# Expert answers returned by token number: indirect stores by GpSimd and plain loads instead of indirect gathers

**Profiler page.** How to read it: one execution, slowest core, us unless ns; L and a number is a source line. 1 busy time by engine, 2 the same in 40 slices (tenths; PEclk the granted TensorE clock), 3 DMA queues, 4 the chain that set the end, 5 groups by cost and what they waited for, 6 DMA issues and landing times. The chain is left out here.

```text
span 906.9 us, 12740 instructions
## 1 busy us (share of the span) xinstructions
PE 730.4 (81%) x4048; PEld 496.6 (55%) x4049; DVE 521.7 (58%) x979; ACT 350.5 (39%) x666; POOL 364.2 (40%) x276
## 2 busy tenths in 40 slices
PE   7699999997999958999971648887878877534958
PEld 5577777775656625666550534554555553212548
DVE  1555555555331103433332377998898898975884
ACT  1233333332422113233211336665655663204973
POOL 0122222220034800000018637788788788530634
PEclk9799999997899969999995668998999897755965
DMA  9980000000001162111102222012202102000002
GB/s 253 397 347 0 0 0 0 0 1 0 1 8 36 33 146 70 40 42 46 46 29 41 45 84 83 12 72 83 82 0 83 83 1 82 0 1 0 0 10 73
DMA packets 35366, 52.83 MB, mean 58 GB/s; under 512 B 18101, under 2 KB 30297, under 8 KB 32985
## 3 DMA queue, kind: packets, MB, share of 16 engines
q1 hardware_dynamic: 19977, 48.55, 15.5%
q0 software_dynamic: 15360, 3.92, 2.3%
HBM read 42.66 MB, written 9.59 MB: 58 GB/s over the span
## 5 line engine op out<-in xcount | busy, mean ns | idle before, releaser
L485 POOL TENSOR_TENSOR arena<-arena 128x904 f32<-128x904 f32 x64 | 125.0, 1953 | 68.3 <-DVE arena L1245 57.2
L1245 DVE TENSOR_TENSOR_SCAN arena<-ps,arena 128x452 f32<-128x452 f32 x128 | 133.6, 1085 | 6.7 <-ACT ps L760 2.1
L760 ACT ACTIVATE ps<-arena,sh_w 128x448 f32<-128x448 f32 x128 | 80.6, 635 | 103.4 <-DVE arena L1245 102.3
L1721 PE MATMUL ps<-arena,const 128*128 128x452 f32 x112 | 68.6, 701 | 34.2 <-POOL arena L489 34.2
L1545 PE MATMUL ps<-arena,work 128*128 x176 | 85.8, 613 | 0.3 <-issue 0.3
L1235 DVE TENSOR_TENSOR arena<-arena,ps 128x904 f32<-128x904 f32 x64 | 69.3, 1083 | 19.2 <-PE ps L1708 19.0
L427 POOL TENSOR_TENSOR xT<-work 128x452 f32<-128x452 f32 x16 | 15.1, 943 | 155.4 <-DVE work L879 155.4
L518 POOL DMA_INDIRECT slots_in<-xn,slot x16 | 38.0, 2375 | 75.0 <-issue 75.0
L489 POOL TENSOR_TENSOR arena<-arena 128x452 f32<-128x452 f32 x56 | 64.1, 1145 | 4.4
L523 POOL MEMSET arena<- 128x464 f32 x1 | 0.5, 485 | 154.3 <-PE ps L1557 154.3
L1030 DVE TENSOR_TENSOR work<-ps,work 128x512 f32<-128x512 f32 x22 | 15.2, 692 | 63.9 <-PE ps L1545 63.9
(11 more groups left out here) (248 smaller groups left out, 1505.9 us busy)
## 6 DMA issues: line engine op xcount, KB each, us to landing
arena<-c_rows SPq DMA_DIRECT2D x8, 1808.0 KB, 6.5
arena<-in_ex_w SPq DMA_DIRECT2D x8, 1536.0 KB, 20.9
slots_in<-work SPq DMA_DIRECT2D x1, 2816.0 KB, 18.4
work<-slots_in SPq DMA_DIRECT2D x22, 128.0 KB, 2.1
slots_out<-work SPq DMA_DIRECT2D x22, 128.0 KB, 1.7
out<-resid SPq DMA_DIRECT2D x8, 224.0 KB
arena<-in_patches SPq DMA_DIRECT2D x3, 576.0 KB, 6.0
sh_w<-in_sh_w SPq DMA_DIRECT2D x1, 1536.0 KB, 11.7
```

The costliest lines, as they stand in the source:

```text
L485: pool.tensor_tensor(read[kp], state[kp], c_all[par][:, 2 * c:2 * c + 2, :].unsqueeze(2).broadcast_to([P, 2, KT, N]), ALU.mult)\
L760: act.activation(decay_ps(n)[:, :, 1:], delta[par].rearrange("p k (b s) -> p (k b) s", b=GB)[:, :, 1:], ACT.Exp, scale=a_neg[:, 2 * c + n: ...
L1245: dve.tensor_tensor_scan(state[kp][:, n].rearrange("p k s -> p (k s)"), decay_ps(n).rearrange("p q s -> p (q s)"), drive[kp][:, n].rearran ...
L1721: pe.matmul(ps[:, 6, 0:KT * N], ident, read[kp][:, 0].rearrange("p k s -> p (k s)"), start=False, stop=False, skip_group_check=True).then_ ...
```

**Old kernel.**

| | before |
|---|---|
| median of 3 runs | 910.02 us (906.89 to 910.08) |
| profiled execution | 908.66 us, span 906.9 us |
| TensorE matmul busy | 730.4 us (81%) |
| VectorE busy | 521.7 us (58%) |
| ScalarE busy | 350.5 us (39%) |
| GpSimd busy | 364.2 us (40%) |
| scatter to slots, L518 (GpSimd) | 16, 38.0 us |
| gather of answers, L527 (GpSimd) | 16, 38.1 us |

**Computes.**

```python
h = h + _L0_attn_ref(_layernorm(h), ...)
h = h + _L0_ffn_ref(_layernorm(h), ...)      # the experts
h = h + _L1_attn_ref(_layernorm(h), ...)     # convolution, scan over 16 states
h = h + _L1_ffn_ref(_layernorm(h), ...)

def _L0_ffn_ref(x, up, gate, down, router, w_up_s, w_gate_s, w_down_s):
    x_ = x.reshape(b * t, c)
    idx = jnp.argmax(x_ @ router.T, axis=-1)             # one expert per token
    onehot = jax.nn.one_hot(idx, router.shape[0], dtype=x.dtype)
    u = jnp.einsum('bc,ehc->ebh', x_, up)
    g = jnp.einsum('bc,ehc->ebh', x_, gate)
    ye = jnp.einsum('ebh,ech->ebc', silu(g) * u, down)
    y = jnp.einsum('ebc,be->bc', ye, onehot)
    ys = silu(x_ @ w_gate_s.T) * (x_ @ w_up_s.T) @ w_down_s.T
    return (y + ys).reshape(b, t, c)
```

**Change tried.** Every row that is scattered to the slots gets a 257th element, the number of its token. The buffer of slots is zeroed as before, but its 257th column starts with a number from 1,808 on that stands for "nobody", one per partition. When a tile is loaded, GpSimd turns that column into integer row numbers (three small operations; padding rows get rows of their own behind the tokens). GpSimd stores each finished tile by an indirect DMA to the rows of its tokens, where the sync queue made a plain store by slot. The 16 gathers are gone; the sync queue loads the answers with eight plain DMAs. A tile's load now waits for GpSimd's reading of the numbers of the tile before in its buffer, and no longer stands behind a store in the queue. The token buffer in SBUF has rows of 257 elements, and VectorE fills in the numbers once, early in the kernel.

```diff
-        xg = [pl.take((D,)) for _ in range(2)]
+        xg_named = [pl.take((D + 1,)) for _ in range(2)]
+        xg = [t[:, 0:D] for t in xg_named]
...
-        slots_in = nc.dram_tensor("slots_in", (SLOTS, D), F32).ap()
-        slots_out = nc.dram_tensor("slots_out", (SLOTS, D), F32).ap()
+        slots_in = nc.dram_tensor("slots_in", (SLOTS, D + 1), F32).ap()
+        answers_e = nc.dram_tensor("answers_e", (T + SLOTS, D), F32).ap()
...
             def load_tile(j, par, first):
                 if not first:
                     sp.wait_ge(xgT_ps, j - 1)
-                sp.dma_start(xg[par], slots_in[bass.ds(j * ETILE, ETILE), :]).then_inc(xg_in[par], 16)
-
-            def store_tile(j, par):
-                sp.wait_ge(ey_ready, j + 2)
-                sp.dma_start(slots_out[bass.ds(j * ETILE, ETILE), :], e_y[par]).then_inc(ey_out[par], 16)
+                    sp.wait_ge(token_kept, 3 * j - 3)
+                sp.dma_start(xg_named[par], slots_in[bass.ds(j * ETILE, ETILE), :]).then_inc(xg_in[par], 16)
...
                 for par in range(2):
                     load_tile(j + par + 2, par, False)
-                    store_tile(j + par, par)
-            for j in (ETILES - 2, ETILES - 1):
-                store_tile(j, j % 2)
+            sp.wait_ge(wq_ready, 2 * FT)
+            for par in range(2):
+                sp.wait_ge(ey_out[par], 16 * (ETILES // 2))
+            for n in range(B // 4):
+                theirs = answers_e[4 * n * S:4 * (n + 1) * S].rearrange("(b s) d -> s b d", s=S)
+                for rows in (slice(0, SROWS), slice(SROWS, S)):
+                    sp.dma_start(xn2[rows, 4 * n:4 * n + 4, :], theirs[rows]).then_inc(gathered[n], 16)
...
             pool.wait_ge(pads_zero, 1)
-            for done in gathered:
-                pool.wait_ge(done, 64)
             split(0, 0)
...
-            pool.wait_ge(scattered, 16 * B)
-            pool.wait_ge(wqT_ps, 2 * FT)
-            pool.wait_ge(ey_ps, ETILES)
+            def keep_tokens(j):
+                pool.wait_ge(xg_in[j % 2], 16 * (j // 2) + 16)
+                named = xg_named[j % 2][:, D:D + 1]
+                pool.tensor_scalar(apart[:, j:j + 1], named, float(T), float(P * j), ALU.is_ge, ALU.mult).then_inc(token_kept, 1)
+                pool.wait_ge(token_kept, 3 * j + 1)
+                pool.tensor_tensor(apart[:, j:j + 1], named, apart[:, j:j + 1], ALU.add).then_inc(token_kept, 1)
+                pool.wait_ge(token_kept, 3 * j + 2)
+                pool.tensor_copy(slot_token[:, j:j + 1], apart[:, j:j + 1]).then_inc(token_kept, 1)
+
+            keep_tokens(0)
+            keep_tokens(1)
+            for j in range(ETILES):
+                pool.wait_ge(ey_ready, j + 2)
+                pool.wait_ge(token_kept, 3 * j + 3)
+                pool.indirect_dma_start(answers_e, bass.IndirectOffsetOnAxis(ap=slot_token[:, j:j + 1], axis=0), e_y[j % 2], None)\
+                    .then_inc(ey_out[j % 2], 16)
+                if j + 2 < ETILES:
+                    keep_tokens(j + 2)
             pool.memset(xpad, 0.0).then_inc(pads_zero, 1)
-            for par in range(2):
-                pool.wait_ge(ey_out[par], 16 * (ETILES // 2))
-            for b in range(B):
-                pool.indirect_dma_start(xn2[:, b, :], None, slots_out,
-                                        bass.IndirectOffsetOnAxis(ap=slot[:, b:b + 1], axis=0)).then_inc(gathered[b // 4], 16)
...
-                    dve.wait_ge(gathered[b // 4], 64)
+                    dve.wait_ge(gathered[b // 4], 32)
```

More of the change, by code:

```diff
@@ L73 @@
 C_RES8 = C_RES + EXPERTS * B
-NCONST = C_RES8 + EXPERTS
+C_TOKEN = C_RES8 + EXPERTS
+C_NOBODY = C_TOKEN + B
+NCONST = C_NOBODY + 1
 class Seq:
@@ L179, in build @@
         attn_nT = pl.take((KT, S))
-        assert pl.at <= WORK - D
-        zero = view(work, WORK - D, (D,))
+        assert pl.at <= WORK - D - 1
+        zero = view(work, WORK - D - 1, (D + 1,))
         sh_w = sb("sh_w", [P, EW])
-        xn2 = sb("xn2", [S, B, D])
+        xn2_named = sb("xn2", [S, B, D + 1])
+        xn2 = xn2_named[:, :, 0:D]
         xT2_flat = sb("xT2", [P, KT * T])
@@ L221, in build @@
         w_int = [pl.take((D // 2,), 88).bitcast(BF16) for _ in range(2)]
-        slots_in = nc.dram_tensor("slots_in", (SLOTS, D), F32).ap()
-        slots_out = nc.dram_tensor("slots_out", (SLOTS, D), F32).ap()
+        slot_token = sb("slot_token", [P, ETILES], I32)
+        apart = sb("apart", [P, ETILES])
+        slots_in = nc.dram_tensor("slots_in", (SLOTS, D + 1), F32).ap()
+        answers_e = nc.dram_tensor("answers_e", (T + SLOTS, D), F32).ap()
         pl = Place(sh_w)
@@ L314, in build @@
                                                                          sem("nm3_ready"))
-        out_done = sem("out_done")
+        out_done, token_kept = sem("out_done"), sem("token_kept")
         moe_in, experts_in, slots_zeroed = sem("moe_in"), sem("experts_in"), sem("slots_zeroed")
@@ L375, in _ @@
             sp.wait_ge(pool_set, 1)
+            sp.wait_ge(cast_done, 5 + KT + 2)
             sp.dma_start(slots_in.rearrange("(t p) d -> p t d", p=P),
-                         zero.unsqueeze(1).broadcast_to([P, ETILES, D])).then_inc(slots_zeroed, 16)
+                         zero.unsqueeze(1).broadcast_to([P, ETILES, D + 1])).then_inc(slots_zeroed, 16)
             sp.wait_ge(tokback_ps, B // 2)
@@ L503, in _ @@
         def _(pool):
-            pool.memset(zero, 0.0).then_inc(pool_set, 1)
+            pool.memset(zero[:, 0:D], 0.0).then_inc(pool_set, 1)
             pool.memset(onesf[:, :], 1.0).then_inc(pool_set, 1)
@@ L517, in _ @@
             for b in range(B):
-                pool.indirect_dma_start(slots_in, bass.IndirectOffsetOnAxis(ap=slot[:, b:b + 1], axis=0), xn2[:, b, :], None).then_inc(scattered, 16)
-            pool.wait_ge(scattered, 16 * B)
-            pool.wait_ge(wqT_ps, 2 * FT)
-            pool.wait_ge(ey_ps, ETILES)
-            pool.memset(xpad, 0.0).then_inc(pads_zero, 1)
-            for par in range(2):
-                pool.wait_ge(ey_out[par], 16 * (ETILES // 2))
-            for b in range(B):
-                pool.indirect_dma_start(xn2[:, b, :], None, slots_out,
-                                        bass.IndirectOffsetOnAxis(ap=slot[:, b:b + 1], axis=0)).then_inc(gathered[b // 4], 16)
+                pool.indirect_dma_start(slots_in, bass.IndirectOffsetOnAxis(ap=slot[:, b:b + 1], axis=0), xn2_named[:, b, :], None).then_inc(scattered, 16)
+            def keep_tokens(j):
[15 more added lines that the diff above has]
+                    keep_tokens(j + 2)
+            pool.memset(xpad, 0.0).then_inc(pads_zero, 1)
             pool_ssm(pool)
@@ L856, in dve_tokens @@
                 dve.tensor_scalar(pos[:, m, :], pos[:, m, :], tok_bias[:, m:m + 1], None, ALU.add).then_inc(cast_done, 1)
+            dve.tensor_copy(zero[:, D:D + 1], const[:, C_NOBODY:C_NOBODY + 1]).then_inc(cast_done, 1)
+            dve.tensor_copy(xn2_named[:, :, D], const[0:S, C_TOKEN:C_TOKEN + B]).then_inc(cast_done, 1)
             dve.wait_ge(cast_done, 5 + KT)
@@ L1821, in _constants @@
     c[:, C_RES8:C_RES8 + EXPERTS] = 1.0
+    c[:S, C_TOKEN:C_TOKEN + B] = np.arange(B)[None, :] * S + np.arange(S)[:, None]
+    c[:, C_NOBODY] = T + np.arange(P)
     return c
```

**Effect.** The edit saved 2.5% of the run time.

The changed kernel takes 885.57 us (median, 884.89 to 887.38) against 909.46 us before: ratio 0.9752, 95% interval 0.9724 to 0.978, 23.9 us less. The forecast was 893.5 us, range 885 to 903, faster.

A forecast was written before the change was run, and what follows sets the result against it. TensorE was taken to pace the expert loop, and the data path back to the tokens to bound everything after the last copy. With 17 us off that path and 1 us allowed for the loop, it predicted 893.5 us, range 885 to 903.

The forecast's parts named there:

- The gathers set the time behind the experts: After the last copy at 470.7 us, store, 16 gathers issued one after the other, adds, layernorm and scan opening bound everything.
- The loop pays nothing: Expert loop: added store and three GpSimd operations, about 3.5 us of a 5.98 us period per tile, should just fit.
- the 1 us allowed for it: Expert loop: allowance of 1 us for vector operations of the weight rounding that may wait for GpSimd, in slack.
- The forecast's slower case: Expert loop: stores landing 18 us after the copy hold every answer buffer, 9.2 us per tile, about 957 us; slower 0.05.
- The landing of the last store: Behind the expert loop: last indirect store issued at about 471 us, landed at about 480.5, first add near 483.5.
- lands like a gather: Last indirect store: holds GpSimd for about 2.4 us and lands as a gather does, 7.4 us later.
- From first add to the C-row write: Adds and layernorm: 483.5 to about 508.5 us, about 2 us won as vector work no longer stands behind descriptor work.
- From the C-row write to the first read product: Scan opening: write and wait about 4 us, C-row load 6.4 us, GpSimd's first read product near 519 us, not 536.11.
- ScalarE no longer waits for the last gathers: Scan opening: without this ScalarE wait, the scan can open as soon as its own inputs are there.
- Behind it the scan is unchanged: After GpSimd's first read product: the scan stays as it was, so the 17 us off the path remain.

**Why the prediction was right, and where its sum was short.**

The kernel went from 909.5 to 885.6 us because 16 slow indirect gathers of 113 rows, which stood between the last expert tile and the scan, were replaced by plain loads. The forecast was 893.5 us, range 885 to 903. It had this cause right. Its sum gave away 8 us, so that the result lies only 0.6 us inside the low edge of the range.

**The gathers set the time behind the experts: right, and the main cause.** The old kernel issued its 16 gathers 2.67 us apart. With these alone put back into the changed kernel it took 909.9 us. With them alone replaced by plain loads in the old kernel (answers left in slot order) it took 881.2 against 908.1.

**The loop pays nothing: right, but for a reason that the forecast did not have.** The forecast took the price of a 113-row gather for the new 128-row store: 2.4 us of GpSimd, 7.4 us to landing. It added the two to about 10 us and found room for that in the 11.5 us until the answer buffer is needed again. The 7.4 us are counted from the issue and already include the 2.4, so its own row gave about 8. Measured, a store of 128 rows holds GpSimd for 1.08 us and lands in 2.5 us; the period stayed at 5.97 us. VectorE was busy 4.8 us longer over the loop (56.3 against 51.5 us between 345 and 475 us), in slack, as forecast, and the 1 us allowed for it was not needed. That the store is cheap is luck: the forecast had not asked what a row count does. With the stores cut to 127 rows each held GpSimd for 2.64 us and landed in 10.7, a tile took 6.5 us, and the kernel took 908.5 us, no better than before the change. The forecast's slower case, 957 us by late landings that hold every answer buffer, is not what happened there: only the last copy waited for a buffer (6.03 us). What slowed the loop was the tile loads: their packets took turns with those of the slow stores (landing in 6.2 us in place of 2.0), and they were issued 1.6 us later, behind GpSimd. The forecast had no such term.

**The landing of the last store: the term that was mis-sized.** The forecast had the last store down at 480.5 us and the first add at 483.5, 8 us earlier than before. Measured, the store is down at 473.07 and the first add comes at 477.51, 13.9 us earlier; the plain loads took 4.4 us to the first add where 3 were estimated. Net 6.0 us that the sum lacked. The step that failed is "lands like a gather", in two ways. About 2 us are the hold counted twice (471 and 7.4 are 478.4, not 480.5). The other 5 are the row count: the gathers' figure is that of 113 rows, not of indirect DMAs. The old kernel with its gathers cut to 112 rows took 888.2 us; each gather was 0.93 us on GpSimd and landed in 2.6 us.

**From first add to the C-row write: right.** 25.0 us forecast, 24.7 measured, 26.9 before. The forecast gave 2 us to vector operations that no longer stand behind GpSimd's descriptor work. Three single-input operations of the layernorm took 3.16 us before and 1.00 us after, 2.16 less.

**From the C-row write to the first read product: 10.5 us forecast, 8.5 measured.** The write and its wait took 1.4 us, not the 4 estimated from the old kernel, where they took 4.3. There the write went out beside the last gathers: with the gathers put back into the changed kernel it took 4.6 us again, and 1.4 in each of the four kernels without 113-row gathers. The C rows were then loaded at 510.1 us and VectorE's first scan was done at 510.5, so the two paths now end almost together.

**ScalarE no longer waits for the last gathers: right.** It sat idle 9.28 us there before the softplus that opens the scan; now it comes to the same instruction without a wait. That turned the 16.0 us at the C-row write into 25.4 us at the first read product.

Together: 17.1 us forecast up to the first read product, plus 6.0, 2.0 and 0.3, is the 25.4 measured there. "Behind it the scan is unchanged" held but for 0.7 us that the scan gave back; 0.8 went behind the scan, in a stretch whose length differed by up to 2.6 us between the six kernels measured, though none of them changes it. The runs explain neither.

**What to carry to other kernels.**

Look at how many rows an indirect DMA has before you take its price, or design around it: 112 and 128 rows cost 1 us on GpSimd and landed in some 2.5 us, 113 and 127 rows cost 2.4 to 2.6 us and landed in 7 to 11. Other row counts were not tried. Cutting the 113-row gathers to 112 rows, with one answer in 113 left out, gave 20 of the 24 us in this kernel; that a separate way for the 113th row would be as cheap was not tried. A price read from a row of one shape is no price for another shape, a time to landing is counted from the issue and already holds the issuing engine's share, and a transfer that moves from the end of a stage into its loop is cheap only if it lands well inside the loop's buffering.

**What the runs showed of the hardware.**

- Rows per indirect DMA of 1 KB rows, GpSimd time and landing: 112 rows 0.93 and 2.6 us; 113 rows 2.37 and 7.4; 127 rows 2.64 and 10.7; 128 rows 1.08 and 2.5. Packets of one: 48 for 112 and for 128 rows, 480 for 113, 528 for 127. The data packets of a 128-row store lay within 0.5 us, those of a 127-row store followed one another over 6.1 us.
- A slow indirect store delays plain loads on another queue: the tile loads landed in 6.2 us beside 127-row stores, in 2.0 beside 128-row ones. Eight of a load's 128 packets alternated with the store's, one every 0.20 us. A write of 14 KB took 4.3 us beside 113-row gathers and 1.4 without them.
- Some single-input VectorE operations end only with GpSimd's descriptor work. From the timeline of the kernel with 127-row stores:

```profile
405.10 2.64 POOL L542 DMA_INDIRECT answers_e<-work,slot_token  x1 [2.63 <-DVE work L1054]
...
405.61 0.35 DVE L1099 TENSOR_SCALAR xn<-xn,winv  x1
406.09 1.74 DVE L1101 TENSOR_SCALAR work<-xn 88x256 bf16 x1
```

  The operation of L1101 takes 0.29 us when GpSimd is free (at 444.94 us in the changed kernel); here it ends at 407.83, just behind the store's 407.74. The one ahead of it (L1099) was not held. The Trainium skill, page "GPSIMD Engine Reference", section "Key points", says that GpSimd shares its SBUF interfaces with VectorE, with contention for VectorE operations in a two-port mode or with two SBUF inputs. The held operations all have a single input, and the trace does not tell their mode. VectorE's adds of the answers, which have two inputs, were not held: 0.41 to 0.43 us beside the gathers as without them.
